# A decoder block on one core: batch 0's q, k and v from raw fp32 weights

**Trace summary.** The page is one execution under the profiler, slowest core; times in us unless marked ns, Lnnn a source line. Parts: engine busy times, 40 slices in busy tenths (PEclk is TensorE's granted clock), DMA queues, the critical chain, the costliest instruction groups (busy, mean ns, idle before and its releaser), DMA issues.

```text
span 1522.4 us, 23192 instructions
## 1 busy us (share of the span) xinstructions
PE 1370.9 (90%) x7616; PEld 685.5 (45%) x7616; DVE 1118.7 (73%) x1885; ACT 546.3 (36%) x1114; POOL 255.1 (17%) x282
## 2 busy tenths in 40 slices
PE   1549999999989999998998996999999999999996
PEld 0214554555545444444444443444444444444443
DVE  2658545554568887888888847888888888888884
ACT  5646546554532233133223324222223232222221
POOL 0222221222212213213213221000000000000000
PEclk9779999999999999999999997999999999999999
DMA  9302544535335343344433329322222232222200
GB/s 367 144 0 89 176 145 158 185 133 171 127 118 174 99 154 140 116 149 139 142 134 127 123 62 294 98 70 83 69 69 74 84 84 75 81 70 69 69 14 28
DMA packets 63572, 178.92 MB, mean 118 GB/s; under 512 B 15361, under 2 KB 26673, under 8 KB 63537
## 3 DMA queue, kind: packets, MB, share of 16 engines
q1 hardware_dynamic: 63536, 178.48, 36.1%
HBM read 153.02 MB, written 25.43 MB: 117 GB/s over the span
## 4 chain that ended last, share of the span: by engine, by line
issue 50%; PE 19%; DVE 12%; POOL 7%; DMA 6%; ACT 3%; SPq 2%; DVEq 0%; POOLq 0%; ACTq 0%
PE ps L458 16%; DMA ctx<-ctx 4%; DVE below L957 3%; POOL simw L1260 2%; PE ps L451 2%; DVE rope_s L801 1%; POOL q L1237 1%; DVE weights L939 1%; PE ps L539 1%; POOL k L1212 1%; DMA weights<-wqT 1%; PE ps L521 1%; DVE rope_c L795 1%; ACT prob L681 1%; DVE dot L1035 1%
## 5 line engine op out<-in xcount | busy, mean ns | idle before, releaser
L458 PE MATMUL ps<-weights,xT 128*128 128x512 f16 x2160 | 484.4, 381 | 17.0 <-DVE xT L839 8.7
L458 PEld LDWEIGHTS ps<-weights,xT 128*128 128x128 f16 x2160 | 208.4, 98 | 262.4 <-DVE xT L839 10.2
L587 PE MATMUL ps<-weights 128*128 128x512 fp8e4 (+1 forms) x1536 | 300.0, 357 | 0.9 <-issue 0.9
L587 PEld LDWEIGHTS ps<-weights 128*128 128x128 bf16 x1536 | 146.8, 98 | 155.9 <-issue 1.4
L458 PE MATMUL ps<-weights 128*128 128x512 f16 x768 | 170.3, 382 | 2.0 <-DVE weights L990 2.0
L613 PE MATMUL ps<-weights 128*128 128x512 fp8e4 x704 | 157.4, 380 | 0.0
L770 ACT ACTIVATE weights<-ps,xscale 128x512 f32<-128x512 f32 x96 | 61.8, 643 | 251.3 <-PE ps L587 251.3
L681 ACT ACTIVATE prob<-prob,negmax,undo 128x128 f32<-128x128 f32 x256 | 122.7, 483 | 28.4 <-DVE negmax L976 28.4
L458 PEld LDWEIGHTS ps<-weights 128*128 128x128 f16 x768 | 74.8, 98 | 95.3 <-issue 5.1
L630 ACT COPY qkT<-ps 128x512 f32<-128x512 f32 x64 | 34.3, 588 | 207.4 <-PE ps L451 207.4
L1232 POOL TENSOR_TENSOR rstd<-rstd,expo 128x1 f32<-128x1 f32 x32 | 17.3, 542 | 535.9 <-DVE rstd L869 535.9
(11 more groups left out here) (132 smaller groups left out, 1775.0 us busy)
## 6 DMA issues: line engine op xcount, KB each, us to landing
wch<-w_ffn SPq DMA_DIRECT2D x96, 688.0 KB, 4.3
wch<-sim_scratch SPq DMA_DIRECT2D x96, 128.0 KB
ternary_scratch<-tern SPq DMA_DIRECT2D x48, 172.0 KB, 1.9
x_in<-xT_in SPq DMA_DIRECT2D x16, 512.0 KB, 6.6
ctx<-ctx SPq DMA_DIRECT2D x16, 512.0 KB
weights<-x SPq DMA_DIRECT2D x16, 512.0 KB, 10.3
x_scratch<-weights SPq DMA_DIRECT2D x16, 512.0 KB, 2.9
weights<-x_scratch SPq DMA_DIRECT2D x16, 512.0 KB, 3.3
```

The source lines that it names most:

```text
L458: ins = nc.tensor.matmul(ps[:, bank], partsT[:, a, t], weights[:, t, w, half * HALF:(half + 1) * HALF], start=(t == 0 and a + w == 0), sto ...
L587: ins = nc.tensor.matmul(ps[:, 2 * w + a, 0:n], xqT[:, t], w8m[:, t, at:at + n], start=(t == 0), stop=(t == KT - 1))
```

**Timings so far.**

| | before |
|---|---|
| median of 3 executions | 1524.08 us (1523.83 to 1526.05) |
| the profiled execution | 1524.17 us |
| its span in the trace | 1522.4 us |
| TensorE matmul busy | 1370.9 us (90%) |
| VectorE busy | 1118.7 us (73%) |
| ScalarE busy | 546.3 us (36%) |
| GpSimd busy | 255.1 us (17%) |
| mean granted TensorE clock | 0.976 of full speed |
| moved by DMA | 178.92 MB, mean 118 GB/s |

**Computes.**

```python
q = (x @ w_q.T).reshape(Bt, S, 16, 64)
k = (x @ w_k.T).reshape(Bt, S, 16, 64)
v = (x @ w_v.T).reshape(Bt, S, 16, 64)
q, k = rope(q), rope(k)
scores = where(causal, einsum('bqhd,bkhd->bhqk', q, k), -1e9) / sqrt(64)
out = einsum('bhqk,bkhd->bqhd', softmax(scores), v).reshape(Bt, S, 1024)
x = layernorm(x + out @ w_out.T)
...
```

**Patch.** Batch 0's q, k and v are computed as plain fp32 products of raw activations and raw weight tiles, as the tiles land; the scales are applied afterwards, in the ropes and in the copy of v. Activations of batch 0 go to the buffer of v, and those of batch 1 are loaded behind w_q and split in the prologue. The norms are summed over the partitions by a matmul with ones instead of by a GpSimd all-reduce. Splits of q, k and six tiles of v follow the products in the prologue, with v's on VectorE alone; two tiles of v, and the squares, the norm and all eight splits of w_out, are in turn 0. The last two raw tiles of w_out get a buffer of their own, and the squares are written to an idle buffer in bf16.

The diff, cut to its core:

```diff
+SPLITS_ACT = [n for n in range(4 * KT) if n % 4 and not 2 * KT <= n < 3 * KT]
...
+        def raw_w(n):
+            return weights[:, n + 2] if n < 4 * KT - 2 else wo_raw[:, n - (4 * KT - 2)]
...
+        def raw_wait(eng, n):
+            m, t = (n - 2) // KT, (n - 2) % KT
+            if n >= 2 and m < 3:
+                if t == KT - 1:
+                    eng.wait_ge(pj_full[1], m + 1)
+                else:
+                    eng.wait_ge(raw_used, (KT - 1) * m + t + 1)
...
 # SyncE
-            sp.dma_start(x_in[:], xT_in[0]).then_inc(x_loaded, 16)
+            sp.dma_start(v[:], xT_in[0]).then_inc(x0_loaded, 16)
             for m, w in enumerate((wqT, wkT, wvT, woT)):
...
-                if m == 1:
-                    sp.wait_ge(parts_ready, 1)
+                if m == 0:
                     sp.dma_start(x_in[:], xT_in[1]).then_inc(x_loaded, 16)
...
 # TensorE
+            def w_total(m):
+                pe.wait_ge(w_squared, KT * (m + 1))
+                nc.tensor.matmul(ps[:, NORM, KT * m:KT * (m + 1)], ones, wsq[:, m], start=True, stop=True) \
+                    .then_inc(w_norm, 1)
+
             def first_qkv(m):
-                pe.wait_ge(parts_ready, 1)
-                for half in range(2):
-                    if m:
-                        pe.wait_ge(pj_free[half], m)
+                at = (PJ, TR, PJ)[m]
+                if m == 2:
+                    for half in range(2):
+                        pe.wait_ge(pj_free[half], 1)
                 for t in range(KT):
-                    pe.wait_ge(w_split, KT * m + t + 1)
+                    if t % 2 == 0:
+                        pe.wait_ge(w_in[m][t // 2], 16)
                     for half in range(2):
-                        for a, w in ((0, 0), (0, 1), (1, 0)):
-                            ins = nc.tensor.matmul(ps[:, PJ + half], xT[:, a, t], w_parts[:, m, t, w, half * HALF:(half + 1) * HALF],
-                                                   start=(t == 0 and a + w == 0), stop=(t == KT - 1 and a == 1))
+                        ins = nc.tensor.matmul(ps[:, at + half], v[:, t * P:(t + 1) * P],
+                                               weights[:, KT * m + t + 2, half * HALF:(half + 1) * HALF],
+                                               start=(t == 0), stop=(t == KT - 1))
...
+                    if t == (KT - 1, KT - 2, KT - 3)[m]:
+                        w_total(m)
 # TensorE, turn
                 proj(3)
+                if isinstance(b, int) and b == 0:
+                    w_total(3)
                 prob_T(1)
                 proj(4)
+                if isinstance(b, int) and b == 0:
+                    pe.wait_ge(w_scale, 4)
                 pv(1)
...
-                if isinstance(b, int) and b == 0:
-                    pe.wait_ge(w_split, KT * 4)
...
+                    product(PJ + c, oT, w_parts[:, 3], c, 3 * KT if first else None).then_inc(pj_full[c], 1)
 # ScalarE, prologue
-            high_x(0)
             for n in range(KT):
                 square(n)
-            for n in range(KT, KT + 2):
-                square(n)
-            for n in range(4 * KT):
-                if n % 4 and n < 3 * KT + 4:
+                if n == 1:
+                    high_x(1)
+            for n in range(2 * KT):
+                square(n + KT)
+                if n in SPLITS_ACT:
                     high_w(n)
...
+            v_chunk(0, 0)
+            v_chunk(0, 1)
 # ScalarE, turn (square_wo and high_wo act in turn 0 only)
                 for w in range(2):
                     copy_bank(w, tr_pair(b, 0), qkT[:, w])
+                square_wo(0, 2)
...
-                high_wo(5)
-                abs_chunk(0)
+                square_wo(2, 5)
+                if not first:
+                    abs_chunk(0)
...
                 exps(1)
-                high_wo(6)
-                high_wo(7)
+                square_wo(5, KT)
+                if first:
+                    abs_chunk(0)
                 abs_chunk(1)
                 oT_high_part(0)
...
-                abs_chunk(4)
-                abs_chunk(5)
+                high_wo(1, 4)
+                if not first:
+                    abs_chunk(4)
+                    abs_chunk(5)
                 oT_high_part(1)
+                high_wo(5, KT)
 # VectorE, turn (split_more acts in turn 0 only)
-                split_wo(2)
+                split_more(2, 6, 7)
                 normalise(0)
...
-                split_wo(3)
+                split_more(2, 7, 8)
                 mask_max(1)
...
-                split_wo(4)
-                split_wo(5)
...
-                split_wo(6)
-                split_wo(7)
                 oT_low_part(0)
...
                     rope(b + 1, 3)
+                if first:
+                    w_factors(3)
...
                     x_maximum(b + 2)
+                split_more(3, 0, 4)
...
                     oT_low_part(1)
+                split_more(3, 4, KT)
 # VectorE, prologue
             x_maximum(0)
             x_factors(0)
-            low_x(0)
...
-            w_sum(0)
+            x_maximum(1)
+            x_factors(1)
+            low_x(1)
             w_factors(0)
-            split_w(0, range(KT - 1))
...
+            first_rope(0)
+            first_rope(1)
+            split_w(0, range(KT))
             w_factors(1)
...
+            first_rope(2)
+            split_w(1, range(2))
+            first_rope(3)
+            split_w(1, range(2, KT))
...
             w_factors(2)
...
+            split_w(2, range(6))
             turns(dve, turn, st, thresholds, DVE_TURN)
 # GpSimd
-            def w_all(m):
-                pool.wait_ge(w_norm, m + 1)
-                st.wait(st.done(nc.gpsimd.partition_all_reduce(wnorm[:, m, 1:2], wnorm[:, m, 0:1], P, RADD)))
-                st.wait(st.done(nc.gpsimd.tensor_scalar(wnorm[:, m, 1:2], wnorm[:, m, 1:2], 1e-36, None, ALU.max)))
-                st.wait(st.done(nc.gpsimd.tensor_tensor(wnorm[:, m, 2:3], wnorm[:, m, 1:2], expo[:, 0, 0:1], ALU.pow)))
-                nc.gpsimd.tensor_tensor(wnorm[:, m, 1:2], wnorm[:, m, 1:2], wnorm[:, m, 2:3], ALU.mult).then_inc(w_norm_all, 1)
+            def w_root(m):
+                pool.wait_ge(w_norm_sum, m + 1)
+                nc.gpsimd.tensor_tensor(wnorm[:, m, 1:2], wnorm[:, m, 0:1], expo[:, 0, 0:1], ALU.pow).then_inc(w_norm_all, 1)
...
             x_all(0)
-            w_all(0)
             x_all(1)
-            w_all(1)
+            pool.wait_ge(set_up, 4)
+            w_root(0)
             rope_add(0, 0)
             rope_add(0, 1)
-            w_all(2)
+            w_root(1)
             rope_add(0, 2)
             rope_add(0, 3)
-            w_all(3)
+            w_root(2)
```

More of the change, by code:

```diff
@@ L145, in decoder @@
         xT = sb("xT", [P, 2, KT, P], F16)
-        xfit = sb("xfit", [P, 8], F32)
+        xfit = sb("xfit", [P, 9], F32)
+        scale0 = sb("scale0", [P, 3], F32)
+        wo_raw = sb("wo_raw", [P, 2, D], F32)
         undo = sb("undo", [P, 3, 2], F32)
@@ L197, in decoder @@
         w_norm = sem("w_norm")
+        w_norm_sum = sem("w_norm_sum")
         w_norm_all = sem("w_norm_all")
+        raw_used = sem("raw_used")
+        x0_loaded = sem("x0_loaded")
         w_scale = sem("w_scale")
@@ L287, in pj_out @@
             return 4 * B - 1 if isinstance(b, int) and b == B - 1 else b * 4 + 6
+        def raw_w(n):
+            return weights[:, n + 2] if n < 4 * KT - 2 else wo_raw[:, n - (4 * KT - 2)]
+        idle_tern = tern[:].rearrange("p a n -> p (a n)")
+        squares = idle_tern.bitcast(BF16)[:, 0:D]
+        ones = idle_tern.bitcast(F32)[:, D // 2:D // 2 + P]
+        def raw_wait(eng, n):
[5 more added lines that the diff above has]
+                    eng.wait_ge(raw_used, (KT - 1) * m + t + 1)
         PJ, TR, SC, OB = 0, 2, 4, 6
+        NORM = 7
         TH, AC = 4, 6
@@ L370, in residual_load @@
                     sp.dma_start(xres, x[bass.ds(b, 1)].rearrange("o s d -> s (o d)")).then_inc(xres_loaded, 16)
-                first = isinstance(b, int) and b == 0
-                if not first:
+                if not (isinstance(b, int) and b == 0):
                     sp.wait_ge(x1_stored, b * 16)
-                    residual_load()
+                residual_load()
                 if not has_next:
@@ L406, in turn @@
                         w_store(CUTS - 1)
-                if first:
-                    sp.wait_ge(w_split, 4 * KT)
-                    residual_load()
                 if not has_next:
@@ L452, in transposes, with product @@
                     ins.then_inc(tr_full[w], 1)
-            def product(bank, partsT, weights, half):
+            def product(bank, partsT, weights, half, split=None):
                 for t in range(KT):
+                    if split is not None:
+                        pe.wait_ge(w_split, split + t + 1)
                     for a, w in ((0, 0), (0, 1), (1, 0)):
@@ L568, in turn @@
                     pe.wait_ge(pj_free[c], pj_out(b))
```

(138 more changed lines are left out.)

35 lines of the change are left out of this document (9 added, 26 removed).

**Forecast.** The prediction took the start to be bound by TensorE's operands, with splits and squares still ordering it; turn 0's output product ending at 142 instead of 168.2 us saves 26 us, giving 1498 us, range 1482 to 1513 us.

**Effect.** Run time went down by 1.7%.

| | after | before, beside it |
|---|---|---|
| median of 4 executions | 1498.43 us (1498.07 to 1498.78) | 1523.95 us (1521.83 to 1526.05) |
| ratio, 95% interval | 0.9833 (0.9816 to 0.985) | |
| the profiled execution | 1498.48 us, span 1496.7 us | |
| busy: TensorE, VectorE, ScalarE, GpSimd | 1385.3, 1123.8, 539.1, 247.2 us | |
| mean granted TensorE clock | 0.980 | |

The account below looks back on a forecast made before the run.

Parts of the forecast that it names:

- The start bound by operands, behind splits, ropes and the GpSimd stall: Before batch 0's turn: TensorE idles 65.8 us ahead of the first projections, behind VectorE's splits and ropes, themselves behind GpSimd's norms.
- Three of four stalls go, one stays behind the activations' maximum: Ahead of batch 0's turn: three of four GpSimd stalls after an all-reduce (next operation 9.2 us late) are removed, one remains.
- A raw product costs 0.6 us per 512 columns, at most double: Prologue, TensorE: 48 raw fp32 products take 29 to 58 us, mostly under other work; estimated from four fp32 transposes taking 0.60 us.
- Batch 1's activations land near 19 us and ScalarE waits for them; squares end near 30 us: Prologue: activations queue behind w_q; ScalarE waits after two squares, then six of 1.06 us plus readout end near 30 us.
- Splits start at 37 us, k is split at 73 us, VectorE enters turn 0 at 88 us: Prologue: norm and two ropes until 37 us, q tiles about 52, k tiles 73, six v tiles on VectorE until 88 us.
- Turn 0's output product ends at 142 us: Turn 0 grows by VectorE's v and w_out splits and ScalarE's eight squares; its output product ends at 142 instead of 168.2 us.
- The later turns keep the lead: Turns after turn 0 are unchanged and keep the lead of 26 us, giving 1498 us.

**Why the prediction was right.**

The time (1498 us said, 1498.43 us measured) and the road to it were right to a few us; what the prediction left open is which removal pays, and one step was put down in part to the wrong engine.

**The main cause.** The kernel is 25 us faster mainly because GpSimd's all-reduces no longer stand between a weight matrix's squares and its scale. Before, an all-reduce of 0.4 to 1.3 us held GpSimd's next operation for 7.1 to 9.2 us, four times, 32.1 us in total, and ropes and splits of each matrix, and with them TensorE, stood behind it. With only the norms summed by a matmul with ones, the old kernel took 0.9885 of its time; one gap of 11.0 us was left, between the all-reduce of batch 1's activations and the k norm. With these activations loaded early besides, so that their all-reduce stood ahead of every norm and 1.8 us of the gap were left on the way of a norm, it took 0.9847, against 0.9824 for the whole change on the same chip: turn 1 started at 145.35 us, where the whole change starts it at 143.23 us and the old kernel at 168.17 us. The other way round, the changed kernel with its norms back on the all-reduce took 1.0078 of the old time. So the raw fp32 products, with all that the change does besides, bring turn 1 forward by 2.1 us more. Beside the changed kernel with its activations loaded as early (turn 1 at 139.73 us) it is 5.6 us: as shipped, the change loads them later and loses 3.5 us by it. What the raw products are worth by themselves no run shows.

The Trainium skill's page "GPSIMD Engine Reference", section 2.1, says that the first call to freshly loaded code costs a load of about 6 us that no instruction in the profile shows. By that rule, the traces agree in kind: the gaps had no releaser, and came only where GpSimd went between an all-reduce and another operation, with 6.7 to 11.3 us after one. They came again at each such change that no other wait covered, and that it is code loading no run here shows.

**Point by point.**

- *The start bound by operands, behind splits, ropes and the GpSimd stall.* Right. TensorE's 65.8 us of idle time ahead of batch 0's products went although every split is still done; 9.1 us for the first weights and 15.2 us ahead of the norms' ones-products are there instead.
- *Three of four stalls go, one stays behind the activations' maximum.* Right in number; the one that stayed, behind the all-reduce for batch 1's activations, cost nothing, since GpSimd had to wait for VectorE's norm sum (10.4 us) while it passed. The prediction named the stalls and the splits taken off TensorE's way side by side and gave neither a share. The runs give the stalls nearly all: 22.8 of the 25.0 us by which turn 1 starts earlier are there without a raw product.
- *A raw product costs 0.6 us per 512 columns, at most double.* Between: w_q's 16 took 15.39 us, 0.96 us each, and all 48 took 49.4 us. The estimate came from transposes, and the trace records a transpose of 128 columns as one pass but a raw product as two. TensorE works longer on the raw products than on the split ones (38.0 us). Even so batch 1's first projection started at 75.21 us, 14.6 us before that of the old kernel with new norms and early activations (89.85 us); only 2.1 us of this were left at turn 1, since the splits still had to be done and more of them stood in turn 0.
- *Batch 1's activations land near 19 us and ScalarE waits for them; squares end near 30 us.* The maximum over them started at 18.02 us, ScalarE waited 9.2 us, the eighth square was read out at 29.0 us. That the wait costs that much was not so: with these activations loaded first, only 3.5 us were won, because the norm's ones-product then stood behind the raw products.
- *Splits start at 37 us, k is split at 73 us, VectorE enters turn 0 at 88 us.* Measured 36.1, 70.2 and 84.2 us.
- *Turn 0's output product ends at 142 us.* Turn 1 began at 143.20 us. Here two errors cancel: the start was 4 us earlier than said and turn 0 longer. The prediction put its length down to VectorE's splits and the w_out squares. For VectorE the trace shows 3.34 us: TensorE waits for probabilities that VectorE, in turn 0 only from 84.2 us on, normalises behind a split of v. Two longer waits stand behind ScalarE's line: TensorE idled 4.56 us for a copy that stood behind a feed-forward sum waiting for its load, and 5.69 us for a bank whose freeing copy stood behind two more sums. With the sums moved behind the copies in that turn, turn 1 started 3.7 us earlier, of which 1.9 us were left a turn later; then the w_out splits, which VectorE and ScalarE share, held the same copy. So both hold turn 0, the one behind the other.
- *The later turns keep the lead.* Right: 25.0 us at turn 1 and at turn 2, 25.7 us at the end.

**What to carry to other kernels.**

When a small cross-engine step gates every stage, price the gap after it and not its own length: a 0.4 us all-reduce cost 7 to 9 us here because of what GpSimd did next, and a sum by a matmul with ones cost a fraction of a us on TensorE. Two changes shipped together must be run apart: here the more laborious one, products from raw weights with the new order of the splits, brought turn 1 forward by 2 to 6 us on top of the other, and without the other it made the kernel slower. An engine that works in order passes its waits on: ScalarE's sums, wanted much later, held two copies that TensorE wanted at once, and taking one such wait away uncovered the next.

**What the runs showed of the hardware that was not expected.**

The gap also comes on the way into an all-reduce: 8.3 us in turn 0 with the norms back on GpSimd, and 7.2 us in the changed kernel ahead of batch 2's activation maximum, each without a releaser in the trace. Where GpSimd waited for VectorE anyway, 6.8 and 6.0 us ahead of the v and w_out norms' all-reduces in the kernel before, the all-reduce started 0.13 us behind VectorE's sum, and no such gap was seen.

The Trainium skill's page "GPSIMD Engine Reference", section 4.1, names GpSimd for a reduction along partitions. For a sum of 8 columns over 128 partitions the measurement here decides otherwise: the matmul with ones took 0.3 to 0.6 us, and the same kernel with GpSimd's all-reduce in its place was slower by 2.5% (1.0078 against 0.9824 to 0.9833).

After the waits of 4.56 and 5.69 us in the changed kernel's turn 0 TensorE's granted clock was lower (a mean of 0.80 of full speed from 118.5 to 125.2 us and of 0.84 while the output product ran, so for a part of each at 1.2 GHz and not 2.4 GHz, and 1.00 from 143.2 to 160 us), and the output product of 48 passes took 12.47 us instead of the 10.53 us of the kernel before: these waits cost more than their length. Behind the wait of 3.34 us the next 24 passes took 5.34 us, no longer than elsewhere; in the run with turn 0's sums last 24 passes took 7.28 us behind one of 3.09 us.
